# Rows of two attention layers: copied tile to tile instead of through DRAM in layer 0, split separately in layer 1, with fewer filler matmuls

### What is the reference?

```python
# layer 0: 16 heads of 16, causal, 512 tokens
proj = layer_norm(x, in_ln_w, in_ln_b) @ W_in.T + b_in
q, k, v, p, y = jnp.split(proj, [256, 512, 768, 1024], axis=-1)
k = (1 - smear) * k + smear * k_prev
pos = jnp.cumsum(jax.nn.sigmoid(y).transpose(0, 2, 1), axis=-1)
scores = einsum('bhid,bhjd->bhij', q / s, k / s) / sqrt(16) + causal - (pos[..., :, None] - pos[..., None, :])
out = (jax.nn.silu(p) * (softmax(scores) @ v)) @ W_out.T      # then a layer norm

# layer 1: 16 heads of 8, then the same against two sets of 256 past states
scores = einsum('bhsd,bhtd->bhst', q, k) * SCALE
output = (softmax(scores) @ v) @ Wo + bo
rq, rk, rv = output @ Wrq + brq, past_states @ Wrk + brk, past_states @ Wrv + brv
rscores = einsum('bhsd,pbhtd->pbhst', rq, rk) * SCALE
recursive_output = (softmax(rscores) @ rv).mean(axis=0)
gate = sigmoid(concat([output, recursive_output]) @ Wg + bg)
output = output * (1.0 - gate) + recursive_output * gate
```

### Which lines change?

Layer 0: the parts are copied from their SBUF tile straight into the rows, one transfer of 256 KB for each place that a part takes (12 in all), as soon as the part is made; the host orders the columns of the weights and scales so that source and destination agree. The positions are copied by ScalarE's queue, one transfer for each part, without DRAM. The tile of the parts now lives as long as the attention.

Layer 1: queries, keys and past keys each have a split of their own, whose high part ScalarE makes from the product in PSUM; VectorE subtracts it from the product again. The product of the past states is made first, its middle and low parts last, and it is stored during the attention block. The values are added behind the splits. The rows still go through DRAM.

Fillers: 4 to 2 before each wait of layer 0, 2 to 1 in layer 1; 10 to 12 at the end of layer 1's projection, 6 to 8 between its attentions. `turn` waits for the maxima before it as well.

The diff, cut to its core:

```diff
+    def copy(self, eng, part, source):
+
+        for n, first in enumerate(self.runs_of):
+            for a in range(RUN):
+                if PART_AT_PLACE[first + a] == part:
+                    rows = self.every(self.offsets[n], self.dh * a, self.dh)
+                    eng.dma_start(rows, source).then_inc(self.loaded[n], 16)
...
-                def store(side, j):
-
-                    sp.dma_start(scr["qk"][0, side, PLACE_OF_PART[j]].rearrange("(c p) t -> p c t", p=P), both(parts[:, j], side)).then_inc(written[side][j], 16)
-
-                def written_all(side, js):
-
-                    for j in js:
-                        sp.wait_ge(written[side][j], 16)
-
                 if tail is not None:
                     tail.load(sp, d)
-                for j, done in enumerate((high, middle, low)):
-                    for side in range(2):
-                        sp.wait_ge(done[side], 1)
-                        store(side, j)
                 sp.wait_ge(QS.zeroed, 1)
                 sp.wait_ge(KS.zeroed, 1)
-                written_all(0, (0, 1))
-                QS.load(sp, 0, scr["qk"][0, 0])
-                written_all(1, (0, 1))
-                KS.load(sp, 0, scr["qk"][0, 1])
-                QS.load(sp, 1, scr["qk"][0, 0])
-                KS.load(sp, 2, scr["qk"][0, 1])
-                written_all(0, (2,))
-                QS.load(sp, 2, scr["qk"][0, 0])
-                written_all(1, (2,))
-                KS.load(sp, 1, scr["qk"][0, 1])
-                some = core.dram["ones"].unsqueeze(1).broadcast_to([PARTS, HEADS, SEQ])
-                sp.dma_start(QS.every(L0_EXTRA, 0, PARTS), some).then_inc(QS.filled, 16)
-                sp.dma_start(KS.every(L0_EXTRA, PARTS, PARTS), some).then_inc(KS.filled, 16)
-                sp.wait_ge(pos_lo, 1)
-                sp.dma_start(scr["pos"].rearrange("j b h t -> h (j b) t"), pparts[:]).then_inc(pos_written, 16)
-                sp.wait_ge(pos_written, 16)
-                sp.dma_start(KS.every(L0_EXTRA, 0, PARTS), scr["pos"][:, 0]).then_inc(KS.filled, 16)
+                for j, done in enumerate((high, middle, low)):
+                    for side, rows_in in enumerate((QS, KS)):
+                        sp.wait_ge(done[side], 1)
+                        rows_in.copy(sp, j, both(parts[:, j], side))
+                    if j == 0:
+                        some = core.dram["ones"].unsqueeze(1).broadcast_to([PARTS, HEADS, SEQ])
+                        sp.dma_start(QS.every(L0_EXTRA, 0, PARTS), some).then_inc(QS.filled, 16)
+                        sp.dma_start(KS.every(L0_EXTRA, PARTS, PARTS), some).then_inc(KS.filled, 16)
...
                 a.activation(pparts[:, 0], pos[:], ACT.Copy).then_inc(pos_hi, 1)
+                a.wait_ge(pos_hi, 1)
+                a.wait_ge(KS.zeroed, 1)
+                a.dma_start(KS.every(L0_EXTRA, 0, 1), pparts[:, 0, :]).then_inc(KS.filled, 16)
                 a.wait_ge(pos_rest, 1)
                 a.activation(pparts[:, 1], pos[:], ACT.Copy).then_inc(pos_mid, 1)
+                a.wait_ge(pos_mid, 1)
+                a.dma_start(KS.every(L0_EXTRA, 1, 1), pparts[:, 1, :]).then_inc(KS.filled, 16)
+                a.wait_ge(pos_lo, 1)
+                a.dma_start(KS.every(L0_EXTRA, 2, 1), pparts[:, 2, :]).then_inc(KS.filled, 16)
...
+                g.wait_ge(gates_in, 1)
...
                     pe.wait_ge(mx_split, u + 1)
+                    if u > 0:
+                        pe.wait_ge(mx_kept, u)
...
-                        pe.wait_ge(came, 16)
+                        pe.wait_ge(came, 16 * rows_in.copied)
...
+    def scalar_high(self, a, product, bias, scale=1.0):
+
+        a.activation(self.parts[:, 0], product, ACT.Identity, scale=scale, bias=bias).then_inc(self.high, 1)
+
+    def scalar_middle(self, a, bias):
+
+        a.wait_ge(self.rest, 1)
+        a.activation(self.parts[:, 1], self.src[:], ACT.Identity, bias=bias).then_inc(self.middle, 1)
+
+    def less_high(self, v, product, scale):
+
+        v.wait_ge(self.high, 1)
+        v.scalar_tensor_tensor(out=self.src[:], in0=product, scalar=scale, in1=self.parts[:, 0], op0=ALU.mult, op1=ALU.subtract).then_inc(self.rest, 1)
+
+    def less_middle(self, v, bias):
+
+        v.wait_ge(self.rest, 1)
+        v.wait_ge(self.middle, 1)
+        v.scalar_tensor_tensor(out=self.parts[:, 2], in0=self.src[:], scalar=bias, in1=self.parts[:, 1], op0=ALU.add, op1=ALU.subtract).then_inc(self.low, 1)
...
-                sp_.store(sp, 0, scr[0])
+                queries.store(sp, 0, scr[0, 0])
+                queries.store(sp, 1, scr[0, 0])
+                keys.store(sp, 0, scr[0, 1])
+                keys.store(sp, 1, scr[0, 1])
+                queries.store(sp, 2, scr[0, 0])
+                keys.store(sp, 2, scr[0, 1])
                 sp.wait_ge(QS.zeroed, 1)
                 sp.wait_ge(KS.zeroed, 1)
-                sp_.stored(sp, 0, (0, 1))
+                queries.stored(sp, (0, 1))
                 QS.load(sp, 0, scr[0, 0])
+                QS.load(sp, 1, scr[0, 0])
+                keys.stored(sp, (0, 1))
                 KS.load(sp, 0, scr[0, 1])
-                QS.load(sp, 1, scr[0, 0])
                 KS.load(sp, 2, scr[0, 1])
-                sp_.store(sp, 1, rscr[0][1:2], slice(1, 2))
-                sp_.stored(sp, 0, (2,))
+                queries.stored(sp, (2,))
                 QS.load(sp, 2, scr[0, 0])
+                keys.stored(sp, (2,))
                 KS.load(sp, 1, scr[0, 1])
                 sp.dma_start(KS.every(L1_MAXIMA, 0, PARTS), core.dram["ones"].unsqueeze(1).broadcast_to([PARTS, HEADS, SEQ])).then_inc(KS.filled, 16)
-                sp_.stored(sp, 1)
...
+                pe.matmul(R, w[:, 3], pastT[:], start=True, stop=True).then_inc(past_made, 1)
+                pe.wait_ge(kept, 1)
+                pe.matmul(Q, w[:, 0], core.XT[:], start=True, stop=True).then_inc(q_made, 1)
+                pe.matmul(K, w[:, 1], core.XT[:], start=True, stop=True).then_inc(k_made, 1)
+                for out, x, wv in ((OWN, core.XT, w[:, 2]), (PAST_V, pastT, w[:, 4])):
                     for q in range(QT):
-                        m = pe.matmul(core.ps[:, 6, q * P:(q + 1) * P], x[:, q * P:(q + 1) * P], wv, start=True, stop=True)
-                    m.then_inc(made, 1)
-                for _ in range(10):
+                        m = pe.matmul(out[:, q * P:(q + 1) * P], x[:, q * P:(q + 1) * P], wv, start=True, stop=True)
+                    m.then_inc(v_made, 1)
+                for _ in range(12):
...
+                a.wait_ge(past_made, 1)
+                past.scalar_high(a, R, cols[:, 2:3])
+                a.wait_ge(q_made, 1)
+                queries.scalar_high(a, Q, bq[:], L1_SCALE)
+                queries.scalar_middle(a, bq[:])
+                a.wait_ge(k_made, 1)
+                keys.scalar_high(a, K, cols[:, 1:2])
+                keys.scalar_middle(a, cols[:, 1:2])
+                past.scalar_middle(a, cols[:, 2:3])
...
+                past.less_high(v, R, unit[:, 1:2])
+                queries.less_high(v, Q, unit[:, 0:1])
+                queries.less_middle(v, bq[:])
+                keys.less_high(v, K, unit[:, 1:2])
+                keys.less_middle(v, cols[:, 1:2])
+                past.less_middle(v, cols[:, 2:3])
+                for n, (out, product) in enumerate(((V, OWN), (RV, PAST_V))):
+                    v.wait_ge(v_made, n + 1)
+                    bias = rows[:, n, :].rearrange("p (h e) -> p h e", h=HEADS)
                     for q in range(QT):
-                        m = v.tensor_tensor(out[:, q, :, 0:L1_DH], core.ps[:, 6, q * P:(q + 1) * P].rearrange("p (h e) -> p h e", h=HEADS), bias, ALU.add)
-                    m.then_inc(vals, 1)
-                    sp_.vector(v, b, slice(None) if b < BATCH else slice(1, 2))
-
-
-def l1_between(core, O, OT, QR, KR, rscr):
+                        own.mark(v.tensor_tensor(out[:, q, :, 0:L1_DH], product[:, q * P:(q + 1) * P].rearrange("p (h e) -> p h e", h=HEADS), bias, ALU.add))
...
+                past.stored(sp, range(PARTS))
...
+                queries.scalar_high(a, core.ps[:, 4, :], bq[:], L1_SCALE)
+                queries.scalar_middle(a, bq[:])
...
-        attention(core, "l0a", causal_plan(), QS, KS, (L0_EXTRA, PARTS), buf["V"], buf["O"], weights_ahead, gate_silu, keepers=4)
+        attention(core, "l0a", causal_plan(), QS, KS, (L0_EXTRA, PARTS), buf["V"], buf["O"], weights_ahead, gate_silu, keepers=2)
...
+        def store_past(sp):
+
+            for j in range(PARTS):
+                past.store(sp, j, scratch["l1r"]["qk"][0, 1])
+
+
+        attention(core, "l1a", full_plan(), QS, KS, (L1_MAXIMA, 0), V, O, store_past)
+        l1_between(core, O, OT, QR, KR, past, scratch["l1r"]["qk"])
...
```

More of the change, by code:

```diff
@@ L40 @@
 PLACE_OF_PART = (1, 0, 2)
+PART_AT_PLACE = (1, 0, 2)
 QUERY_RUNS = (0, 0, 1)
@@ L193, in load, with __init__ @@
         sp.dma_start(self.every(self.offsets[n], 0, self.rows), place).then_inc(self.loaded[n], 16)
+    def copy(self, eng, part, source):
```

(137 more changed lines are left out.)

38 lines of the change are left out of this document (12 added, 26 removed).

### What does the profiler show before the change?

How to read it: one execution, slowest core, us unless ns; L and a number is a source line. 1 busy time by engine, 2 the same in 40 slices (tenths; PEclk the granted TensorE clock), 3 DMA queues, 4 the chain that set the end, 5 groups by cost and what they waited for, 6 DMA issues and landing times. The chain is left out here.

```text
span 1265.4 us, 18189 instructions; the slowest of 8 cores (1258.8 to 1265.4 us)
## 1 busy us (share of the span) xinstructions
PE 1064.9 (84%) x6124; PEld 594.2 (47%) x6124; DVE 527.4 (42%) x1736; ACT 542.0 (43%) x2255; POOL 231.5 (18%) x705
## 2 busy tenths in 40 slices
PE   3547743996986589999999999999999999997874
PEld 2124422222223235555566666666666666664543
DVE  0725464752744711111244443443443444434444
ACT  0314412461562214444455554555554555543321
POOL 0301242110212300000012211211221222213331
PEclk9778876997996679999999999999999999999997
DMA  7561003002000010000000000000000000000000
GB/s 172 147 167 36 1 1 89 2 1 67 3 2 1 0 50 1 1 1 1 1 2 1 2 1 1 1 1 1 1 1 2 1 2 1 1 1 1 1 1 8
DMA packets 24357, 24.48 MB, mean 19 GB/s; under 512 B 4664, under 2 KB 22443, under 8 KB 23611
## 3 DMA queue, kind: packets, MB, share of 16 engines
q1 hardware_dynamic: 24254, 23.23, 6.8%
HBM read 19.70 MB, written 3.33 MB: 18 GB/s over the span
## 5 line engine op out<-in xcount | busy, mean ns | idle before, releaser
L1819 PE MATMUL ps<-rnn_busy,ident_bf 128*128 128x512 bf16 x1470 | 407.7, 379 | 0.0
L2021 ACT ACTIVATE rnn_act<-ps 64x1 f32<-64x1 f32 x1024 | 167.4, 163 | 300.6 <-PE ps L1928 284.3
L2240 DVE SCALAR_TENSOR_TENSOR rnn_history<-rnn_act,tail_sign 128x1 f32<-128x1 f32 x512 | 112.3, 219 | 434.0 <-ACT rnn_act L2023 433.7
L1929 PE MATMUL ps<-rnn_history,early_rnn_wh 128*128 128x1 f32 x1024 | 195.8, 261 | 0.0
L1928 PEld LDWEIGHTS ps<-rnn_history,early_rnn_wh 128*64 128x64 f32 x1024 | 97.8, 134 | 202.4 <-DVE rnn_history L2240 175.2
L1819 PEld LDWEIGHTS ps<-rnn_busy,ident_bf 128*128 128x128 bf16 x1470 | 153.9, 120 | 65.8 <-issue 4.1
L1929 PEld LDWEIGHTS ps<-rnn_history,early_rnn_wh 128*128 128x128 f32 x1024 | 152.2, 188 | 7.6
L1928 PE MATMUL ps<-rnn_history,early_rnn_wh 128*64 128x1 f32 x1024 | 141.4, 207 | 0.9 <-DVE rnn_history L2240 0.9
L2023 ACT ACTIVATE rnn_act<-ps 128x1 f32<-128x1 f32 x512 | 87.7, 171 | 12.3
L587 PE MATMUL ps<-l_KS,l_QS 128*128 128x512 bf16 (+1 forms) x192 | 65.2, 365 | 18.0 <-DMA l_QS<-l0a_mparts 7.0
L578 PE MATMUL ps<-busy,ident_bf 128*128 128x512 bf16 x96 | 35.0, 453 | 32.9 <-PEq L155 32.9
(11 more groups left out here) (493 smaller groups left out, 1437.6 us busy)
## 6 DMA issues: line engine op xcount, KB each, us to landing
ex_w_in<-in_L_ffn_w_in SPq DMA_DIRECT2D x4, 512.0 KB, 7.9
ex_w_out<-in_moe_w_outT SPq DMA_DIRECT2D x4, 512.0 KB, 8.7
tail_w_in<-in_L_attn_W_in SPq DMA_DIRECT2D x1, 1552.0 KB, 9.8
scratch_qk<-l0p_parts SPq DMA_DIRECT2D x6, 256.0 KB, 3.3
l_QS<-scratch_qk SPq DMA_DIRECT2D x3, 512.0 KB, 8.6
l_KS<-scratch_qk SPq DMA_DIRECT2D x3, 512.0 KB, 9.8
w_routed<-in_moe_wT SPq DMA_DIRECT2D x1, 1024.0 KB, 6.6
early_moe_up<-in_moe_gate_upT SPq DMA_DIRECT2D x1, 1024.0 KB, 6.1
```

Of the source, the lines that this page charges most:

```text
L1819: pe.matmul(idle_ps, core.ident_bf[:], busy[:], start=True, stop=True)
L1929: pe.matmul(ff[:, k:k + 1], wh[:, 0, :], history[:, k:k + 1], start=False, stop=True, skip_group_check=True).then_inc(summed, 1)
L2021: a.activation(act[hf * RNN_H:(hf + 1) * RNN_H, k % 2, 1:2], gates[:, k:k + 1], ACT.Tanh).then_inc(bent_s, 1)
L2240: v.scalar_tensor_tensor(out=history[:, k + 1:k + 2], in0=act[:, k % 2, 1:2], scalar=w.sign[:], in1=act[:, k % 2, 0:1], op0=ALU.add, op1=A ...
```

### What were the times without the change?

| what | value |
|---|---|
| time, median of 3 runs | 1269.9 us (1269.04 to 1272.51) |
| the profiled execution: time, span of the slowest core | 1267.24 us, 1265.4 us |
| spans of the 8 cores | 1258.8 to 1265.4 us |
| TensorE, VectorE, ScalarE, GpSimd busy | 84%, 42%, 43%, 18% |
| layer 0: attention block begins, first score row | 77.9 us, 85.2 us |
| layer 1: attention block begins, first score row | 220.9 us, 225.8 us |
| layer 1, past states: attention block begins, first score row | 307.2 us, 311.6 us |

### What was expected?

A chain of blocks bounds the kernel where the change acts, none beginning before the last has ended on every engine. Savings of 11.8 + 6.5 + 1.6 - 0.5 = 19.4 us give about 1250.5 us, range 1244 to 1259.

### Faster or slower?

New time over old: 0.9865, so faster.

The changed kernel took 1251.67 us (median of 4 runs, 1250.04 to 1261.78), the kernel before 1269.47 us on the same chip: 17.8 us less, ratio 0.9865 with a 95% interval of 0.9816 to 0.9914. Measured a second time, beside the kernel before again, the same changed kernel took 1249.26 against 1269.46 us (0.983, 0.9794 to 0.9865). The forecast was 1250.5 us.

The account below looks back on a forecast made before the run.

Parts of the forecast that it names:

- which wait holds the block: Layer 0's projection: SyncE's queue holds the block open for 12 us after VectorE's last product.
- 11.8 us earlier: Layer 0: without store and return trip, VectorE ends near 64.7 us and the attention begins near 66.1 instead of 77.97.
- this wait only moves with the block: Layer 0's attention: TensorE's 7.0 us wait for the first maxima, behind SyncE's weights, shifts along; shorter filler run adds nothing.
- the past keys' store held layer 1's block: Layer 1's projection: store and its wait leave the block, SyncE ends near 215 instead of about 219.5 us: 4.5 us.
- the fillers, 2.0 and 0.9 us: Layer 1: removing six of 12 fillers saves 2.0 us after the projection; fewer fillers between the attentions save about 0.9.
- 0.5 more for the clock: Loss set against the gains: score rows run at the lower clock behind fewer fillers, 0.5 us.
- 8.1 less 0.5: Layer 1: 6.5 us from its projection and 1.6 between the attentions, less 0.5 for score rows at the lower clock.
- feared slow copies: Layer 0: 1 KB pieces copied at a third of the loads' speed delay rows and maxima some 20 us: about 1274 us.

### Why the forecast held, and which of its terms were off

The forecast was 1250.5 us with a range of 1244 to 1259; 1251.67 us were measured, and 1249.26 in a second measurement. The total held by luck: two errors of opposite sign cancelled, some 4 to 7 us too little for layer 0 and some 2 to 3 us too much for layer 1.

**Main cause: layer 0's projection block ends about 18 us earlier** (47.0 to 29.1 us, median of eight cores), and three things do it; the first two were measured each by itself, the third on top of both. (1) SyncE no longer stores the positions behind 3 MB of row loads, and no longer waits 8.6 us for that store: with the positions' copy alone the kernel took 1263.81 instead of 1271.96 us, and that block was 9.7 us shorter. (2) GpSimd's zeroing is held back until VectorE's small work is done: that line alone gave 1266.37 instead of 1271.96 us, 5.4 us of the block. (3) The rows are copied from tile to tile: this, put on top of both together with fewer fillers and one more wait of TensorE, took the kernel from 1258.55 to 1253.27 us, 2.9 us in the block and 1.5 behind it. The fillers have no part in that, as the whole change with the old counts shows the same stages; the added wait was not separated.

**Right: which wait holds the block.** The forecast read that SyncE's queue held the block open long after VectorE, and that the attention would begin right behind VectorE's last product. It does: in the changed kernel VectorE ends at 59.37 us, the attention begins at 60.3.

**Missed: when VectorE itself gets there.** The forecast took "11.8 us earlier" for layer 0, since it counted from the first high part at 54.24 us as if that could not move. It moved: the first high part comes 7.8 us earlier after the block's begin (7.1 us as the median of the cores), and VectorE's end 5.9 us earlier, where the forecast had it 0.9 us later. In the kernel before, a normalisation of 0.35 us took 6.95 us beside GpSimd's two memsets of 3.51 us, and TensorE waited 6.96 us for it. The diff held the line that undoes this, and the forecast did not price it. The Trainium skill, "SBUF — State Buffer", section "Who interferes with whom", says that a `tensor_scalar` of VectorE in a two-port mode and a GpSimd instruction exclude each other, and that the loser waits for the whole instruction. The trace, which does not name the mode, agrees with that rule, and shows more: memsets that follow each other directly kept VectorE out for both (6.95 us). The `tensor_scalar` that read PSUM was not held: at 42.91 us, across the end of the first memset and the start of the second in the changed kernel, it took 0.75 us, as it did with no memset beside it.

**Missed: "this wait only moves with the block".** The forecast let the wait for the first maxima go along unchanged. From the attention's begin to the first exponential it took 18.9 us before and 20.9 us after (20.5 in the second trace); two other executions with layer 0's rows and positions through DRAM took 19.4 and 20.2. With the positions' copy alone it was 22.2: SyncE's weight loads then meet the rows that are still under way, and the time from their first issue to the maxima's transfer grew from 14.6 to 18.3 us (17.1 and 17.4 in the two traces of the changed kernel). Some 1 to 2 us of the 18 went there. So layer 0 was worth 15.7 to 18.7 us, in two measurements of it alone (15.8 by its stages), not 11.8.

**Right in part: the past keys' store held layer 1's block.** The forecast gave 4.5 us to this store and the wait for it, and the block is 5.0 us shorter in every kernel with this part (21.6 to 16.6 us). By the trace the store and its wait are some 3.4 us of that: 1.6 us of SyncE's issues ahead of the last loads, and 1.8 us less from SyncE's last issue to the attention. The other 1.7 us are the first row load's, issued 10.6 instead of 12.3 us after the block's begin, since the queries now have a split of their own; the forecast had no term for it. The two were not run apart, so this division is read from the trace and not shown by a run.

**Missed: the fillers, 2.0 and 0.9 us.** The forecast counted the removed fillers as time. Their place was taken by the loads: on the slowest core the first row came 4.6 us after the block's begin with 6 fillers and 4.8 with 12 before (4.5 and 4.9 as medians, 4.0 in the second trace), for TensorE waited 1.45 us for a load. It then ran some ten row and filler matmuls 0.43 us apart at the lower clock (granted 0.53 of full speed in these 5 us, 1.00 from 209 us on). The way to the first exponential, for which the forecast had 2.0 and 0.9 us less and 0.5 more for the clock, changed by -0.3 to +0.8 us in the three traces with fewer fillers. With the filler counts of before put back in the changed kernel, it took 1250.43 us beside 1271.46: 21.0 us less, where the fewer fillers gave 17.8 and 20.2. Layer 1 was thus worth 4.5 to 5.9 us (alone: 1265.60 against 1271.46 us) where 8.1 less 0.5 were forecast.

In sum: forecast 11.8 + 8.1 - 0.5 = 19.4; measured 15.7 to 18.7 for layer 0, 4.5 to 5.9 for layer 1, and 17.8 and 20.2 for both. The feared slow copies did not come to the forecast's 20 us: 12 copies of 256 KB landed 5.6 and 6.5 us after their issue (medians of queries and keys; up to 7.4 and 9.0 in other traces), where the loads of 512 KB took 8.6 and 9.8. That is half the bytes in some two thirds of the time or more, and TensorE stood 3.3 us for the copies ahead of its first row (1.3 us with the old 24 fillers there), where it had not stood for the loads.

Open: whether the 17.8 and the 20.2 us differ for more than scatter and the stretches at a lower clock; the kernel before alone took 1269.46 to 1271.96 us in its medians. The extra wait of TensorE ahead of the maxima's product was not tried by itself, nor layer 1's splits without the moved store.

### What carries over to other kernels?

Before pricing a chain by its rows, look in it for an operation that takes many times what its siblings of the same shape take, and at what the neighbour engine runs over exactly that stretch: here a moved memset was worth 5.6 us. A small transfer that goes through DRAM behind large ones waits for the whole queue, and if a block waits for it, it can be worth more than the large ones: here 8.2 us beside 5.3. Filler matmuls that bridge a wait for data cost nothing until the data are there; count as saved only what lies behind the last landing.

### What was not expected of the hardware?

- A VectorE operation on 128 columns from SBUF to SBUF took 6.95 us while GpSimd ran two memsets of 3.51 us back to back, and one of 512 columns 3.34 us under the second of two; with no memset beside them such operations take 0.35 and 0.49 us.
- SyncE issues the same list of weight loads in 14.6 to 15.6 us (three executions) when the last row load was issued some 13 us ahead of them, and in 17.6 and 18.3 us (two) when it was issued 3.5 us ahead (medians of eight cores, from the first to the transfer behind them).
- The mean granted clock of two neighbouring cores was between the two levels in one attention (0.81 in the stretches 86 to 100 and 100 to 115 us on core 2, 0.74 and 0.81 on core 3), while TensorE was as busy as on the others; from the first to the last exponential it took them 44 us instead of 39 to 40. The kernel with only the zeroing held back and the positions copied showed the same 44 us on the same two cores in its execution, so it does not hang on the rest of the change.
